# Keys projected turned in chunk pairs, with their rows brought back through HBM

## The chip, the cores and the metric

The kernel runs on one core of a Trainium2 chip. Its time is the device time of one execution in microseconds (us); the median of three runs stands for it. TensorE (PE, its weight loads PEld), VectorE (DVE), ScalarE (ACT), GpSimd (POOL) and the DMA queue of SyncE (SP) each run their own instructions in order and meet at semaphores.

## The reference

`x` is 4 sequences of 512 rows of 512 columns. For 16 heads of width 128 and 64 slots:

```
q, k = rope(x Wq'), rope(x Wk');  v, g = x Wv', x Wg';  s = clip(x Ws1' Ws2' + bs2)
es = exp(s);  enz = 1 / cumsum(es);  A = tril(q k' / sqrt(128))
ok = enz * (A es);  qv = softmax(ok);  W2 = tril((qv * enz) es');  o = W2 v
out = (rmsnorm(o) * silu(g)) Wo'
```

Then a layernorm of x plus `out`, a scaled linear layer with its residual, and a second layernorm. The causal sums over earlier rows are kept as states: es' k and es' v over all chunks so far.

## The kernel before, in words

**Tiling.** Four groups of four heads (HG) are the outer loop, the four sequences the next (a *batch* here), and four chunks of 128 rows, c = 0 to 3, the inner one: 64 steps, numbered i, with n = i + 1. A step finishes chunk i and projects for chunk n, and queries for chunk i + 2. At its start TensorE projects the queries for two heads and *two* chunks at a time, in turned form (head dimension on partitions): `project_q`, 24 matmuls of 256 columns, since the hidden states lie in pairs of chunks (`hs_hi`, `hs_lo`; every product is three matmuls of split operands). Keys, values and gates go one chunk at a time through `project` (line 1045), 12 matmuls of 512 columns each, with rows on partitions.

**The step on TensorE**, an order written out by hand in `step` (lines 1189 to 1357): query projection; `okT` (1221, and 1225 with the state); key projection into `bank_kg`; two transposes of `okT` (1245); slots (1254); value projection; then for c < 3 gate projection, transposes of `prob` (1271), four transposes of the new keys (`turn_k`, 1077), transposes of `es` (1087), W2 (1292, 1296), the states' sums (1330), o (1316), transposes of the state s1 (1338), scores of the next chunk (1103), the output projection of chunk i - 1 (`project_out`). For c = 3 the output projection comes right behind the `prob` transposes, and the gate projection behind W2; there are no states.

**Rope.** VectorE multiplies queries (771, 774) and keys (756, 762) by cosines and sines, GpSimd adds the halves (483, 488). Keys are so made as rows in `kv`, from which the states are summed; TensorE turns them and ScalarE copies them to `kT` for the scores.

**The trip of o.** The gated and normed o of chunk i - 1 is turned in 32x32 blocks by VectorE (`turn_blocks`, 841), written to HBM by four DMAs of SP (404), read back as `oT_raw` by one (407) when those have landed, split by ScalarE (`oT_hi`) and VectorE (`oT_lo`), and used by `project_out`. ScalarE works in its order: softmax exponential (672), `exp_s` (583), `oT_hi`, values out of PSUM.

**Weights.** For the last batch of a group (`last`) the next group's weights are loaded (one 1 MB DMA per matrix) and split into a high part (ScalarE) and a low part (VectorE; GpSimd for WK, 532).

Of the kernel before, what the change touches and what calls it, by code (L numbers as in the profile page):

```python
# [21 lines left out]
P = 128  # L22
# [24 lines left out]
for name, width in (("cos", CB * 64), ("sin", CB * 128), ("cos_q", T), ("sin_q", T), ("keep", P), ("identity", P), ("gnorm", 1), ("one", 1), ("u_own", 1), ("u_hi", 1), ("w_own", 1), ("w_hi", 1),  # L47
                    ("ws2", HEADS * M)):
    start = sum(stop - first for first, stop in SMALL.values())
    SMALL[name] = (start, start + width)  # L50
# [4 lines left out]
def gated_slot_attention_block(nc, hs_cols, hs_rows, w_groups, ws1, small_in, ffn_w, ffn_scale, ffn_bias, out):  # L55
    with ExitStack() as ctx:
# [13 lines left out]
        o_dram = nc.dram_tensor("o_scratch", (P, F), F32, kind="Internal").ap()  # L70
# [9 lines left out]
        small = sb("small_ops", SMALL_COLS)  # L80
        cos_t, sin_t, cos_q, sin_q, keep, ident, gn, one_row, u_of_own, u_of_hi, w_of_own, w_of_hi, ws2_raw = [small[:, a:b] for a, b in SMALL.values()]
# [10 lines left out]
        masked, o_sq, kT = [sb(n, F)[:, :] for n in ("masked", "o_sq", "kT")]  # L92
# [9 lines left out]
        qT = [sb(f"qT{s}", HG * 2 * P) for s in range(2)]  # L102
        rope_a, rope_b = sb("rope_a", F), sb("rope_b", F)
        esT = sb("esT", H)
# [8 lines left out]
        o_blocks, oT_raw = sb("o_blocks", F), sb("oT_raw", F)  # L113
# [44 lines left out]
        def quarters(t):  # L158
# [4 lines left out]
            (qT[0][:, 0:D], kv[0][:, 0:D], kv[1][:, 0:D], qT[0][:, D:2 * D]), (kT, kv[0][:, D:2 * D], kv[1][:, D:2 * D], o_sq), (gate[0], gate[1], masked, rope_a))]  # L163
# [4 lines left out]
        for name in ("first", "second"):  # L168
# [18 lines left out]
        w_hi_made, w_lo_made, wk_lo_made, wo_hi_made, wo_lo_made = [  # L187
            sem(n) for n in ("w_hi_made", "w_lo_made", "wk_lo_made", "wo_hi_made", "wo_lo_made")]
# [3 lines left out]
        kT_mm, pT_mm, ok_mm, oT_mm, s1_mm = [sem(n) for n in ("kT_mm", "pT_mm", "ok_mm", "oT_mm", "s1_mm")]  # L192
        s1_made, k_states_made = sem("s1_made"), sem("k_states_made")
        q_turned, q_summed, k_turned, k_summed = [sem(n) for n in ("q_turned", "q_summed", "k_turned", "k_summed")]
        kT_made, v_made, states_made, a_masked, w2_masked = [
            sem(n) for n in ("kT_made", "v_made", "states_made", "a_masked", "w2_masked")]
        th_made, gate_made, s_clipped, es_made, esT_made, cumsT_made = [
            sem(n) for n in ("th_made", "gate_made", "s_clipped", "es_made", "esT_made", "cumsT_made")]
        o_blocks_made, o_blocks_out, oT_in = [sem(n) for n in ("o_blocks_made", "o_blocks_out", "oT_in")]
        ok_scaled, ok_maxed, ok_shifted, prob_made, prob_summed, pT_made = [  # L200
# [22 lines left out]
        def out_is_late(c):  # L223

            return c < CB - 1
# [7 lines left out]
        def kT_bank(c):  # L233
            return bank_a if out_is_late(c) else bank_t
# [27 lines left out]
        def next_raw_in(m, g):  # L262

            return g * 3 + (2 if m == WK else 3) if SLOT[m] == 0 else g * 2 + (1 if m == WQ else 2)
# [5 lines left out]
                     [o_sq, o_gated[:, :], states[:, :], gate[1]]]  # L270
# [38 lines left out]
        def turned_blocks(t):  # L309
            return t[:, :].rearrange("p (a h x) -> p h a x", h=HG, x=32)  # L310
# [28 lines left out]

        def kv_of(slot, which):  # L340
            return kv[slot].rearrange("p (h e x) -> p h e x", e=2, x=P)[:, :, which, :]
# [7 lines left out]
        def _(sp):  # L349
# [22 lines left out]
            sp.dma_start(small[:, 0:TABLE_COLS], small_in[:, 0:TABLE_COLS]).then_inc(const_in, 16)  # L372
# [3 lines left out]
            sp.dma_start(small[:, TABLE_COLS:], small_in[:, TABLE_COLS:]).then_inc(ws2_in, 16)  # L376
# [7 lines left out]
            sp.wait_ge(k_mm, 1)  # L384
# [14 lines left out]

            def turn_o(j):  # L400
                sp.wait_ge(o_blocks_made, j)
                to = o_dram.rearrange("(b r) (a x) -> a r b x", r=32, x=P)
                for a in range(4):
                    sp.dma_start(to[a], o_blocks[32 * a:32 * a + 32, :].rearrange("r (b x) -> r b x", x=P)
                                 ).then_inc(o_blocks_out, 16)
                sp.wait_ge(o_blocks_out, 64 * j)
                sp.dma_start(oT_raw[:, :], o_dram).then_inc(oT_in, 16)

            def step(u, g, b, c, last, left):
# [19 lines left out]
                if c == 3 and last:  # L429
# [6 lines left out]
                if c == 1 and last:  # L436
                    sp.wait_ge(wo_hi_made, g + 1)
                    sp.wait_ge(wo_lo_made, g + 1)
                    load_w(WK, g + 1)
                if c == 2 and last:  # L440
                    w_split(g * 4 + 1, g * 3 + 1)
                    load_w(WV, g + 1)

# [3 lines left out]
                if not out_is_late(c):  # L447
                    store_part(i - 1)
                if c == 3 and last:
                    w_split(g * 4 + 4, g * 3 + 3)  # L450
                    load_w(WO, g + 1)
# [7 lines left out]
            sp.wait_ge(part_made, STEPS)  # L459
            sp.dma_start(x_dram[STEPS + CHUNKS], part[0][:, :]).then_inc(stored[0], 16)  # L460
# [10 lines left out]
        def _(pool):  # L471
# [14 lines left out]
            def k_sum(slot, n):  # L486
                pool.wait_ge(k_turned, n)
                pool.tensor_tensor(kv_of(slot, 0), per_head(rope_a[:, :]), per_head(rope_b[:, :]), ALU.add).then_inc(k_summed, 1)  # L488
# [4 lines left out]
            k_sum(0, 1)  # L493
# [24 lines left out]
            def step(u, g, b, c, last, left):  # L518
# [5 lines left out]
                if c % 2 and i + 4 <= STEPS:  # L524
                    hs_split(i + 3)
                if left:
                    k_sum((c + 1) % 2, done(u, c, 1))
                    if c % 2 and i + 4 <= STEPS:
                        hs_split(i + 4)
                    if last and c == 2:  # L530
                        pool.wait_ge(w_hi_made, g * 4 + 2)
                        pool.tensor_tensor(w_lo[WK][:, :], w_raw[SLOT[WK]][:, :], w_hi[WK][:, :].bitcast(F32),
                                           ALU.subtract).then_inc(wk_lo_made, 1)
# [15 lines left out]
        def _(act):  # L549
# [34 lines left out]

            def from_bank(dst, src, wait, n, made):
                act.wait_ge(wait, n)
                copy(dst, src).then_inc(made, 1)
# [20 lines left out]
            from_bank(kv_of(0, 1), per_head(bank_qv[:, :]), v_mm, 1, v_made)  # L608
            act.wait_ge(g_mm, 1)
            act.activation(gate[0][:, :], bank_kg[:, :], ACT.Tanh, scale=0.5).then_inc(th_made, 1)  # L610
            from_bank(esT[:, :], esT_acc, esT_mm, 1, esT_made)
            from_bank(kT[:, :], bank_t[:, :], kT_mm, 1, kT_made)
# [32 lines left out]
            def step(u, g, b, c, last, left):  # L645
                i, n = done(u, c), done(u, c, 1)
                if last and c == 3:
                    w_split(WV, next_raw_in(WV, g))
# [15 lines left out]
                if last and c == 3:  # L664
                    w_split(WG, next_raw_in(WG, g))
# [6 lines left out]
                act.activation(prob, prob, ACT.Exp).then_inc(prob_made, 1)  # L672
                if not left:
                    tick(2, 2)
                if left:
                    exp_s((c + 1) % 2, n)
# [6 lines left out]
                if left:  # L683
                    from_bank(kv_of((c + 1) % 2, 1), per_head(bank_qv[:, :]), v_mm, n, v_made)
                if last and c == 2:
                    w_split(WK, next_raw_in(WK, g))
# [4 lines left out]

                def turned_es():
                    act.wait_ge(w2_mm, i)
                    from_bank(esT[:, :], esT_acc, esT_mm, n, esT_made)

                def gate_and_k():
                    act.wait_ge(g_mm, n)
                    act.activation(gate[(c + 1) % 2][:, :], bank_kg[:, :], ACT.Tanh, scale=0.5).then_inc(th_made, 1)
                    from_bank(kT[:, :], kT_bank(c)[:, :], kT_mm, n, kT_made)

                def square_o():
                    act.wait_ge(o_mm, i)
                    act.activation(by_parity(o_sq[:, :]), paired(1), ACT.Square).then_inc(o_squared, 1)

                if out_is_late(c):
                    gate_and_k()
                    turned_es()
                    act.wait_ge(states_mm, carried(u, c))
                    copy(state_of(states, 0), state_of(bank_c, 0)).then_inc(k_states_made, 1)
                    copy(state_of(states, 1), state_of(bank_c, 1)).then_inc(states_made, 1)  # L710
                    square_o()
                    from_bank(s1[:, :], s1_acc, s1_mm, carried(u, c), s1_made)
                else:
                    if left:
                        turned_es()
                        gate_and_k()
                    else:
                        tick(3, 3)
                    square_o()
# [10 lines left out]
        def _(dve):  # L730
# [21 lines left out]
            def rotate(chunk, bank_in, turned, n):  # L752

                halves = "p (r x) -> p r x"
                x = bank_in[:, :].rearrange(halves, x=DK // 2)
                dve.tensor_tensor(rope_a[:, :].rearrange(halves, x=DK // 2), x,
                                  over_heads(cos_t[:, 64 * chunk:64 * chunk + 64], 2 * HG), ALU.mult)
                sins = sin_t[:, 128 * chunk:128 * chunk + 128]
                for half in range(2):
                    x = bank_in[:, :].rearrange("p (h e x) -> p h e x", e=2, x=DK // 2)[:, :, 1 - half, :]  # L760
                    y = rope_b[:, :].rearrange("p (h e x) -> p h e x", e=2, x=DK // 2)[:, :, half, :]
# [695 lines left out]
```

## Time and profile before

| | |
|---|---|
| median of 3 runs (lowest to highest) | 1430.35 us (1430.33 to 1430.42) |
| profiled execution | 1429.93 us |
| its span, first to last instruction | 1428.1 us |
| granted TensorE clock, mean | 0.998 |

Outside the span lie 1.83 us of the profiled execution, and that execution is 0.42 us under the median. Columns of rows: a line of code, engine, operation, the tile written and those read, shape, count, busy time; "idle before" is the time in which the engine had nothing running, with what ended it.

### The profile page before, as it was taken

What the parts mean: (1) busy time and instruction counts of PE and PEld (TensorE: products, weight loads), DVE (VectorE), ACT (ScalarE), POOL (GpSimd) and SP (SyncE); (2) the same over time, 40 slices, a digit from 0 to 9 for tenths busy, and PEclk for the clock granted to TensorE, in tenths of its full rate; (3) what the DMA queues carried; (4) which work ended last, traced back from release to release, by engine and by line L of the source; (5) the groups of instructions that cost most, each with busy time, mean ns of one, the idle gap of its engine ahead of it and who ended that gap; (6) DMA issues with size and microseconds to landing.
All of it is one profiled execution on the core that took longest, in us unless ns stands there. A gap on an engine that the chain in (4) does not pass through costs nothing.

```text
span 1428.1 us, 22753 instructions
## 1 busy us (share of the span) xinstructions
PE 1370.6 (96%) x8944; PEld 1134.3 (79%) x8944; DVE 1027.7 (72%) x1808; ACT 428.4 (30%) x857; POOL 443.6 (31%) x376
## 2 busy tenths in 40 slices
PE   7899999999999999999999999999999999999988
PEld 5788888788787878878778887887787788888766
DVE  6877776677876767667876766667777666767777
ACT  5322322233222322223332222223323222322346
POOL 2222232233332322223433222323432322232245
PEclk9999999999999999999999999999999999999999
DMA  6121221233221122123322212222321221222233
GB/s 247 31 67 57 62 75 55 91 101 111 89 75 53 61 74 74 52 89 134 106 65 67 74 53 67 75 78 93 126 91 58 75 68 52 67 67 84 87 126 118
DMA packets 83192, 117.47 MB, mean 82 GB/s; under 512 B 9232, under 2 KB 41616, under 8 KB 80784
## 3 DMA queue, kind: packets, MB, share of 16 engines
q1 hardware_dynamic: 80496, 111.32, 24.4%
q10 hardware_dynamic: 2592, 4.72, 0.9%
q8 instruction: 71, 1.16, 0.3%
q14 instruction: 33, 0.27, 0.1%
HBM read 78.52 MB, written 37.49 MB: 81 GB/s over the span
## 4 chain that ended last, share of the span: by engine, by line
PE 76%; DVE 16%; issue 3%; POOL 3%; DMA 1%; ACT 1%; SPq 0%; POOLq 0%; ACTq 0%; DVEq 0%
PE bank_kg L1045 21%; PE bank_t L1045 9%; PE bank_qv L1045 8%; PE bank_wo L1316 4%; PE bank_a L1045 4%; PE bank_qv L1062 3%; PE bank_qv L1065 3%; PE bank_qv L1064 3%; PE bank_c L1330 3%; PE bank_a L1103 3%; PE bank_wo L1292 3%; PE bank_wo L1221 2%; DVE rope_b L774 2%; DVE oT L732 2%; DVE w_lo L732 1%
## 5 line engine op out<-in xcount | busy, mean ns | idle before, releaser
L513 POOL TENSOR_TENSOR rms<-var,minus_half 128x4 f32<-128x4 f32 x64 | 65.1, 1018 | 511.4 <-DVE var L1016 511.4
L1045 PE MATMUL bank_kg<-w_hi,hs_hi 128*128 128x512 f32 x504 | 207.3, 411 | 2.2 <-DVE w_lo L732 2.2
L1045 PE MATMUL bank_kg<-w_hi,hs_lo 128*128 128x512 f32 x504 | 199.1, 395 | 0.0
L1045 PE MATMUL bank_kg<-w_lo,hs_hi 128*128 128x512 f32 x504 | 198.8, 394 | 0.0
L672 ACT ACTIVATE prob<-prob 128x256 f32<-128x256 f32 x64 | 26.7, 418 | 536.6 <-DVE prob L953 536.6
L483 POOL TENSOR_TENSOR qT<-rope_a,rope_b 128x512 f32<-128x512 f32 x64 | 82.6, 1291 | 247.8 <-DVE rope_b L774 247.8
L1062 PE MATMUL bank_qv<-hs_hi,w_hi 128*128 128x256 f32 x496 | 140.4, 283 | 0.7 <-issue 0.7
L1065 PE MATMUL bank_qv<-hs_hi,w_lo 128*128 128x256 f32 x496 | 138.5, 279 | 0.0
L1064 PE MATMUL bank_qv<-hs_lo,w_hi 128*128 128x256 f32 x496 | 138.5, 279 | 0.0
L1045 PE MATMUL bank_t<-wo_hi,oT 128*128 128x512 f32 x376 | 128.6, 403 | 0.0
L488 POOL TENSOR_TENSOR kv<-rope_a,rope_b 128x512 f32<-128x512 f32 x64 | 82.5, 1289 | 137.8 <-DVE rope_b L762 137.8
L1045 PEld LDWEIGHTS bank_kg<-w_hi,hs_hi 128*128 128x128 f32 x504 | 94.4, 187 | 32.5 <-issue 13.4
L823 DVE RECIPROCAL enzT<-cumsT 128x256 f32<-128x256 f32 x64 | 112.2, 1753 | 2.2
L1045 PEld LDWEIGHTS bank_kg<-w_hi,hs_lo 128*128 128x128 f32 x504 | 94.7, 188 | 23.2
L477 POOL TENSOR_TENSOR hs_lo<-hs_raw,hs_hi 128x512 fp32r<-128x512 f32 x63 | 96.6, 1533 | 43.6 <-ACT hs_hi L551 43.6
L1045 PEld LDWEIGHTS bank_kg<-w_lo,hs_hi 128*128 128x128 f32 x504 | 94.7, 188 | 19.3
L1045 PE MATMUL bank_qv<-w_hi,hs_hi 128*128 128x512 f32 x252 | 100.1, 397 | 4.5 <-DVE w_lo L732 4.5
L1045 PE MATMUL bank_qv<-w_hi,hs_lo 128*128 128x512 f32 x252 | 100.0, 397 | 0.0
L1045 PE MATMUL bank_qv<-w_lo,hs_hi 128*128 128x512 f32 x252 | 99.9, 396 | 0.0
L1062 PEld LDWEIGHTS bank_qv<-hs_hi,w_hi 128*128 128x128 f32 x496 | 93.2, 188 | 2.7 <-issue 0.9
L1064 PEld LDWEIGHTS bank_qv<-hs_lo,w_hi 128*128 128x128 f32 x496 | 92.9, 187 | 1.8
L1065 PEld LDWEIGHTS bank_qv<-hs_hi,w_lo 128*128 128x128 f32 x496 | 93.3, 188 | 0.0
(212 smaller groups left out, 3008.8 us busy)
## 6 DMA issues: line engine op xcount, KB each, us to landing
w_raw<-w_groups SPq DMA_DIRECT2D x16, 1024.0 KB, 5.3
x_scratch<-part SPq DMA_DIRECT2D x64, 256.0 KB, 2.0
hs_raw<-hs_cols SPq DMA_DIRECT2D x63, 256.0 KB, 3.2
o_scratch<-o_blocks SPq DMA_DIRECT2D x252, 64.0 KB, 1.8
oT_raw<-o_scratch SPq DMA_DIRECT2D x63, 256.0 KB, 2.7
part<-x_scratch SPq DMA_DIRECT2D x48, 256.0 KB, 3.0
part<-hs_rows SPq DMA_DIRECT2D x16, 256.0 KB, 3.0
w_raw<-x_scratch SPq DMA_DIRECT2D x16, 256.0 KB, 3.0
```

The costliest lines, as they stand in the source:

```text
L477: pool.tensor_tensor(in_pair(hs_lo, j), tiles_of(hs_raw[(j - 1) % 2][:, :]), in_pair(hs_hi, j).bitcast(F32), ALU.subtract).then_inc(hs_lo_ ...
L483: pool.tensor_tensor(qT[pair % 2][:, F * half:F * half + F], rope_a[:, :], rope_b[:, :], ALU.add).then_inc(q_summed, 1)
L488: pool.tensor_tensor(kv_of(slot, 0), per_head(rope_a[:, :]), per_head(rope_b[:, :]), ALU.add).then_inc(k_summed, 1)
L513: pool.tensor_tensor(rms[:, :], var[:, :], minus_half[:, :], ALU.pow).then_inc(rms_made, 1)
L732: return dve.tensor_tensor(dst, src, hi.bitcast(F32), ALU.subtract)
L823: dve.reciprocal(enzT[:, :], cumsT[slot][:, :])
L1045: mm = pe.matmul(dst, x, y, start=start and n == 0, stop=stop and n == 2, **kw)
L1062: pe.matmul(out_cols, w_hi[WQ][:, w_cols], hi, start=k == 0 and x == 0, stop=False, skip_group_check=True)
L1064: pe.matmul(out_cols, w_hi[WQ][:, w_cols], lo, start=False, stop=False, skip_group_check=True)
L1065: mm = pe.matmul(out_cols, w_lo[WQ][:, w_cols], hi, start=False, stop=k == KT - 1, skip_group_check=True)
L1103: mm = pe.matmul(bank_a[:, P * h:P * h + P], kT[:, P * h:P * h + P], qT_of(n, h), start=True, stop=True)
L1316: mm = pe.matmul(o_of(h), masked[:, head], kv[now][:, 2 * P * h + P:2 * P * h + 2 * P], start=False, stop=True, skip_group_check=True)
```

## The change

Keys are projected like queries: `project_turned` serves both, two heads and two chunks at a time, and a step projects keys for chunk i + 2. The rope on keys now works on the turned form and GpSimd's sum is `kT` itself, so the transposes on TensorE and ScalarE's copy of `kT` go. The rows of the keys, which only the states need (c < 3), come from `turn_k_blocks` (VectorE) and `turn_k` (SP), a second trip of the same form as that of o, ahead of it in both queues. Several orders change with it:

- TensorE: gate projection ahead of the `prob` transposes in all steps; states ahead of W2; scores right behind W2 (c = 3: ahead of it); output projection behind o for c < 3, ahead of o for c = 3.
- ScalarE: `oT_hi` ahead of `exp_s`. VectorE: `turn_blocks` of c = 0 behind `okT`, `mask_a` and the reciprocal (`invert_sums`) ahead of the gating of o, `make_gate` and `sum_es` ahead of `mask_w2`; `esT` has two buffers.
- Weights: WQ and WK are loaded at c = 0, WG and WV at c = 2 ahead of the trips; the low parts of WK and WG are made by GpSimd.
- Before the loop the keys of chunks 1 and 2 are both projected, and both rotated.

The core of the diff: helpers, SP's step, then the steps of VectorE, ScalarE and TensorE.

```diff
-            def project_q(n, dst, k):
+            def project_turned(m, n, dst):
...
+            def turn_k(n, slot):
+                sp.wait_ge(k_blocks_made, n)
+                for a in range(4):
+                    sp.dma_start(by_block(k_dram, a), rows_of_block(k_blocks, a)).then_inc(k_blocks_out, 16)
+                sp.wait_ge(k_blocks_out, 64 * n)
+                sp.dma_start(kv[slot][:, 0:F], k_dram).then_inc(k_in, 16)
...
-                if c and i > 2:
+                if i > 2:
                     store_part(i - 2)
+                if has_state(c):
+                    turn_k(carried(u, c), c % 2)
                 if i > 1:
                     turn_o(i - 1)
...
+            def turn_k_blocks(j, n):
+                dve.wait_ge(k_summed, 2 * ((j - 1) // 2) + 2)
+                if n > 1:
+                    dve.wait_ge(k_blocks_out, 64 * (n - 1))
+                dve.transpose(blocks_first(k_blocks[:, :]),
+                              of_chunk(kT, j).rearrange("p h (b x) -> p h b x", x=32)).then_inc(k_blocks_made, 1)
...
-                if i > 1:
-                    turn_blocks(i - 1)
+                if has_state(c):
+                    turn_k_blocks(i, carried(u, c))
...
+                if i > 1 and c:
+                    turn_blocks(i - 1)
...
                 dve.scalar_tensor_tensor(okT, okT_acc, SCALE, enzT[:, :], ALU.mult, ALU.mult).then_inc(ok_scaled, 1)
+                if i > 1 and not c:
+                    turn_blocks(i - 1)
...
-                if left:
-                    exp_s((c + 1) % 2, n)
...
                     from_bank(per_block(oT_hi), turned_blocks(oT_raw), oT_in, 16 * (i - 1), oT_hi_made)
                 if left:
-                    from_bank(kv_of((c + 1) % 2, 1), per_head(bank_qv[:, :]), v_mm, n, v_made)
+                    exp_s((c + 1) % 2, n)
+                    from_bank(all_v((c + 1) % 2), per_block(bank_qv[:, :]), v_mm, n, v_made)
...
-                    project(WK, bank_kg, n).then_inc(k_mm, 1)
+                    project_turned(WK, i + 2, bank_kg).then_inc(k_mm, 1)
...
-                def turn_k():
-                    pe.wait_ge(k_summed, n)
-                    transposes(kv[nxt], kT_bank(c), apart=2 * P).then_inc(kT_mm, 1)
...
+                if left:
                     pe.wait_ge(esT_made, i)
                     turn_es(nxt, n)
+                if has_state(c):
+                    pe.wait_ge(k_in, 16 * carried(u, c))
                     for h in range(HG):
+                        acc = bank_c[64 * (h % 2):64 * (h % 2) + 64, 2 * P * (h // 2):2 * P * (h // 2) + 2 * P]
+                        mm = pe.matmul(acc.rearrange("m (e a x) -> m e a x", e=2, x=32),
+                                       es[now][:, M * h:M * h + M], both_of(now, h),
                                        start=c == 0 and h < 2, stop=True, skip_group_check=True)
```

## Rows read from the trace of the kernel before

**Rows 1.** The page, part 1: busy time, share of the span, instructions.

```profile
PE 1370.6 (96%) x8944; PEld 1134.3 (79%) x8944; DVE 1027.7 (72%) x1808; ACT 428.4 (30%) x857; POOL 443.6 (31%) x376
```

**Rows 2.** Busy time per engine over one batch: PE, PEld, DVE, ACT, POOL, clock.

```profile
865.60:948.30 82.70, 81.35 (x538) 67.64 (x538) 56.78 (x101) 20.89 (x46) 23.57 (x20) 1.00 0.21 64
```

**Rows 3.** Waits of TensorE and of SP's queue: us in total, times, longest.

```profile
PE bank_a L1045 <- DVE oT L732: 19.5, 16, 3.0
PE bank_wo L1245 <- DVE okT L943: 4.2, 16, 0.3
...
SPq L407 <- DMA o_scratch<-o_blocks: 97.6, 63, 3.1
```

**Rows 4.** Timeline of TensorE, one batch from its c = 0 on.

```profile
874.11 1.13 PE L1103 MATMUL bank_a<-qT,kT 128*128 128x128 f32 x8
...
875.00 0.36 PE L1062 MATMUL bank_qv<-hs_hi,w_hi 128*128 128x256 f32 x1
...
888.10 0.60 PE L1077 MATMUL bank_a<-small_ops,kv 128*128 128x128 f32 x4
888.54 0.38 PE L1087 MATMUL bank_e<-small_ops,es 128*128 128x128 f32 x2
...
895.39 0.28 PE L1062 MATMUL bank_qv<-hs_hi,w_hi 128*128 128x256 f32 x1
...
898.10 0.28 PE L1065 MATMUL bank_qv<-hs_hi,w_lo 128*128 128x256 f32 x1
...
908.83 0.38 PE L1087 MATMUL bank_e<-small_ops,es 128*128 128x128 f32 x2
...
946.82 0.38 PE L1271 MATMUL bank_t<-small_ops,prob 128*128 128x128 f32 x2
948.32 0.50 PE L1045 MATMUL bank_a<-wo_hi,oT 128*128 128x512 f32 x1 [1.13 <-DVE oT L732]
```

**Rows 5.** The chain that ended last, in order of time: start, us, what (gate projection).

```profile
885.24 2.80 PE bank_kg L1045 x12
```

**Rows 6.** Timeline of VectorE in that c = 0: variance, block turn, rope of the queries.

```profile
876.21 0.16 DVE L1016 SCALAR_TENSOR_TENSOR var<-sum_sq,eps_sum 128x4 f32<-128x4 f32 x1
...
878.68 0.71 DVE L841 STREAM_TRANSPOSE o_blocks<-o_gated 128x512 f32<-128x512 f32 x1 [1.71 <-POOL o_gated L515]
...
879.99 1.39 DVE L774 TENSOR_TENSOR rope_b<-bank_qv,small_ops 64x512 f32<-64x512 f32 x2
```

**Rows 7.** Timeline of SP's queue in that c = 0: the trip of o.

```profile
879.42 1.77 SPq L404 DMA_DIRECT2D o_scratch<-o_blocks  x4
882.55 0.34 SPq L407 DMA_DIRECT2D oT_raw<-o_scratch  x1
```

**Rows 8.** Timeline of ScalarE in that c = 0: exp_s, then oT_hi.

```profile
884.87 0.42 ACT L583 ACTIVATE es<-s_clip 128x256 f32<-128x256 f32 x1 [1.17 <-DVE s_clip L804]
885.33 0.63 ACT L551 ACTIVATE oT<-oT_raw 128x512 fp32r<-128x512 f32 x1
```

**Rows 9.** Timeline of all engines before the loop.

```profile
10.24 0.61 PE L1145 MATMUL bank_qv<-part,w_raw 128*128 128x128 f32 x4
...
15.60 3.60 PE L1131 MATMUL bank_kg<-w_raw,part 128*128 128x512 f32 x8
...
28.74 0.41 DVE L732 TENSOR_TENSOR ws_split<-ws_raw,ws_split 128x256 fp32r<-128x256 f32 x1
...
31.12 1.27 POOL L477 TENSOR_TENSOR hs_lo<-hs_raw,hs_hi 128x512 fp32r<-128x512 f32 x1 [3.46 <-ACT hs_hi L551]
```

**Rows 10.** Timelines of VectorE, GpSimd and TensorE around changes of group.

```profile
1015.71 2.71 DVE L820 TENSOR_TENSOR_SCAN cumsT<-ones,cumsT,esT 128x128 f32<-128x128 f32 x2
...
1013.22 4.54 POOL L532 TENSOR_TENSOR w_lo<-w_raw,w_hi 128x2048 fp32r<-128x2048 f32 x1 [2.31 <-ACT w_hi L551]
...
612.86 0.50 PE L1045 MATMUL bank_a<-wo_hi,oT 128*128 128x512 f32 x1 [1.13 <-DVE oT L732]
...
782.86 0.50 PE L1045 MATMUL bank_a<-wo_hi,oT 128*128 128x512 f32 x1 [1.13 <-DVE oT L732]
```

More of the change, by code:

```diff
@@ L269, in gated_slot_attention_block @@
                      [kv[1][:, 0:F], kv[1][:, F:2 * F], qT[1][:, 0:F], qT[1][:, F:2 * F]],
-                     [o_sq, o_gated[:, :], states[:, :], gate[1]]]
+                     [w2_and_sq, o_gated[:, :], states[:, :], gate[1]]]
         def first_cols(k):
@@ new lines, in step @@
+                if i > 1:
+                    lo(per_block(oT_lo), turned_blocks(oT_raw), per_block(oT_hi), oT_hi_made, i - 1, oT_lo_made)
+                if i == 1:
+                    first_lo(WG, 2, 4)
+                if c == 1 and b == 0:
+                    dve.wait_ge(wo_hi_made, g + 1)
+                    dve.scalar_tensor_tensor(wo_lo[:, :], w_raw[0][:, :], gn, wo_hi[:, :].bitcast(F32),
+                                             ALU.mult, ALU.subtract).then_inc(wo_lo_made, 1)
+                if last and c == 1:
+                    w_split(WQ, g * 4 + 1)
@@ L1010, in step @@
+                mask_w2(i)
+                if left:
+                    mask_a(n)
+                    invert_sums((c + 1) % 2, n)
+                else:
+                    x1T_split(2, 2)
+                    add_part(STEPS - 1, bank_t)
                 dve.wait_ge(o_squared, i)
@@ L1036, in _ @@
             tick(5, 1)
-            last_part()
+            add_part(STEPS, bank_a)
             last_phase(dve, 4, tick, begin=6, before=2 * LAST)
@@ L1231, in step @@
                     turn_x1(1, 1)
-                if left:
+                if i + 2 <= STEPS:
                     pe.wait_ge(gate_made, i)
-                    if last and c == CB - 1:
+                    if i == 1:
+                        pe.wait_ge(k_turned, 2)
+                    if last and c == 2:
+                        pe.wait_ge(w_hi_made, g * 4 + 2)
                         pe.wait_ge(wk_lo_made, g + 1)
@@ L1320, in step @@
-                if out_is_late(c):
-                    project_gate()
-                    turn_prob()
-                    turn_k()
+                pe.wait_ge(prob_made, i)
+                if i > 2:
+                    pe.wait_ge(part_made, i - 2)
+                for r in range(2):
+                    mm = pe.transpose(bank_t[:, P * r:P * r + P], prob[:, P * r:P * r + P], ident)
+                mm.then_inc(pT_mm, 1)
+                if left:
                     pe.wait_ge(esT_made, i)
@@ L1332, in step @@
                                        start=c == 0 and h < 2, stop=True, skip_group_check=True)
                     mm.then_inc(states_mm, 1)
-                    o_products()
+                elif left:
+                    scores(n)
+                pe.wait_ge(pT_made, i)
+                pe.wait_ge(esT_made, i)
+                if left:
+                    pe.wait_ge(s_clipped, n)
+                for h in range(HG):
+                    rows, at = slice(64 * (h % 2), 64 * (h % 2) + 64), slice(P * (h // 2), P * (h // 2) + P)
+                    mm = pe.matmul(w2_of(h), esT[now][rows, at], pT[rows, at], start=True, stop=True)
@@ L1335, in step @@
+                if c:
+                    for h in range(HG):
+                        rows, at = slice(64 * (h % 2), 64 * (h % 2) + 64), slice(P * (h // 2), P * (h // 2) + P)
+                        mm = pe.matmul(o_of(h), pT[rows, at], s2_of(h), start=False, stop=False,
+                                       skip_group_check=True)
+                mm.then_inc(w2_mm, 1)
+                if has_state(c):
+                    scores(n)
                     pe.wait_ge(k_states_made, carried(u, c))
@@ L1339, in step @@
                     mm.then_inc(s1_mm, 1)
[L1340 to L1357 removed]
+                else:
+                    project_out()
+                if not left:
+                    turn_x1(2, 2)
+                pe.wait_ge(w2_masked, i)
+                for h in range(HG):
+                    head = slice(P * h, P * h + P)
+                    mm = pe.matmul(o_of(h).rearrange("t (a x) -> t a x", x=32), w2_and_sq[:, head], v_of(now, h), start=False, stop=True,
+                                   skip_group_check=True)
+                mm.then_inc(o_mm, 1)
+                if has_state(c):
+                    project_out()
             def ws2_cols(g, next_group):
```

427 lines of the change are left out of this document (170 added, 257 removed).

## The prediction

> **What bounds the kernel now.** I read the page first: TensorE is busy 96% of the span, VectorE 72%, GpSimd 31% [rows 1]. A busy matmul may still wait, so I read one ordinary batch next: 82.70 us, TensorE busy in 81.35 of them at a granted clock of 1.00 [rows 2]. That is the bound, and its order of instructions is dense; what is left to win is work taken off TensorE and the few waits on its own list. That list is short: 16 waits for `oT`, 19.5 us, and 16 for `okT`, 4.2 us [rows 3], one of each per batch. The timeline places them: at c = 3 the output projection starts at 948.32 where the `prob` transposes before it went out at 946.82 [rows 4]; at c = 0 the gated o comes late because it is the last thing that c = 3 makes. So the change must be judged by TensorE's instruction list, and by whether each thing that TensorE asks for has come by then.
>
> **What TensorE is rid of.** The four key transposes take from 888.10 to 888.54, 0.44 us a step [rows 4]; 1.76 a batch. The keys' 12 matmuls of 512 columns become 24 of 256, the same columns in all; the queries' 24 go out in 2.71 us from first to last [rows 4], 0.118 each, so 2.83, where 12 of the plain form go out in 2.80 [rows 5]. The turned form costs between nothing and 0.1 more; I take these 0.03 a step, +0.12 a batch. The wait at c = 3: 1.50 us lie between 946.82 and 948.32, of which the two transposes need 0.22 (half of four); 1.28 goes, because gate projection, `es`, scores and W2 now stand in between and `oT` is long there. The wait for `okT` at c = 0 (4.2/16 = 0.26) goes too, since `turn_blocks` no longer stands ahead of the rope there. Together 1.76 + 1.28 + 0.26 - 0.12 = 3.18 us a batch.
>
> The states and o now read keys and values in pieces of 32 columns. No row shows TensorE reading such pieces; VectorE reads `o_gated` and writes blocks in them at 0.71 us per 512 columns [rows 6], no more than half of the 1.39 for two plain ones. I take nothing; at half speed the two groups (about 1.0 us each) would cost some 118 us over the run. I give that 3% and leave it outside the range. A gain I see no reason for.
>
> **What VectorE gets.** The rope in turned form needs two instructions of 512 columns on half the partitions, 1.39 for both, where the rows took two of 256: at that pace 0.7 more a step; and a block turn of 0.71 at c < 3 [rows 6]. 0.7 + 0.53 on average is 1.2 us a step, 5 a batch, on an engine that is idle for some 26 of 82.7 us [rows 2]: hidden, if no deadline breaks. Without that cover each us that the softmax chain is late costs a us; between 0 and 5 a batch, and I take nothing, since the chain below keeps its times.
>
> **The new deadline at c = 0.** This is the step that decides. `exp_s` on ScalarE now stands behind `oT_hi`, so TensorE's transposes of `es` wait for the trip of o. Count from the moment TensorE leaves o of c = 3 (now 874.11, the scores' start; after the change the query projection starts there). The normed o is there 4.57 later (878.68, when the block turn starts at once) [rows 4, 6]. After the change VectorE is then in the rope: variance done at 2.26 (876.21 + 0.16) [rows 6], `add_part` to 2.9, the keys' block turn to 3.5 (about 0.7 each), rope and `okT` 2.4 more, 5.9; the block turn of o ends at 6.6. On SP the keys' trip starts at 3.5. First write to read-back issue takes 3.13 (879.42 to 882.55) [rows 7], then 0.4 for the issue: SP is free at 7.05, after 6.6. The second trip: read-back issue at 10.2, and ScalarE starts `oT_hi` 2.78 later (882.55 to 885.33), at 13.0 [rows 7, 8]. `exp_s` follows by 0.5 and takes 0.42: 13.9. TensorE asks for it at 888.54 - 875.00 = 13.54 now [rows 4]; less 0.44, 0.26 and plus 0.03: 12.87. So it waits 1.1, and about 0.3 more, since `tanh`, `sum_es` and W2's mask are pushed back behind it: 1.4 a batch. Bounds: 0.8 if the first trip does not hold the second, 3.5 if both are as slow as the slowest (SP waits 1.55 on average for the writes, 3.1 at most [rows 3]; 1.36 in the trip shown).
>
> At c = 1 and 2 the same sum runs from the query projection: variance 0.2 ahead of it (the reciprocal now stands between mask and gating), normed o 2.3 behind that, 2.1, key turn to 1.5, SP free of it at 5.05, `oT_hi` at 10.95, `exp_s` done at 11.9; TensorE asks at 908.83 - 895.39 = 13.44, less 0.41: 13.03 [rows 4]. Slack 1.1; nothing. The keys are back at 7.4, and the states want them at 13.3: nothing; if the cover went, each us late is a us. c = 3 has no key trip.
>
> A batch: -3.18 + 1.4 = -1.78, times 16: -28.5 us.
>
> A rule of the Trainium skill speaks against the change: the page "VectorE: DVE Perf Modes", section "Rules for kernel authors", says to turn 128x128 on TensorE where the result may go to PSUM, as VectorE turns only 32x32 blocks. The rows price TensorE's turn at 0.44 us on the engine that bounds; by the rule the detour is the dearer way, and the sum would end near the slower rival below. I hold with the row, as TensorE is the full engine.
>
> **Before the loop.** Keys in turned form: the queries' passage shows 5.36 us for three of four parts (10.24 to 15.60) [rows 9], so 7.15 instead of 3.6: all behind it on TensorE is some 3.6 later, and with it the last pieces VectorE makes (28.74 becomes 32.3). Then the second rope, 2.07, GpSimd's second sum, 1.29, and only then its two splits of hidden states, the last of which ends now at 32.39 (31.12 + 1.27): 32.3 + 2.07 + 1.29 + 2 x 1.3 = 38.3. +5.9, because the first step's queries need it (0 if those splits were early, 7 at most). At the end, step 63 has neither query nor key projection, so TensorE reaches `es` at about 9.6 and meets the trip at 11.9; with VectorE's ticks ahead of `pT` I estimate +2.5 there, +1 in step 64: +3.5.
>
> **Changes of group**, three. Now two batches with a change between take 170.00 (612.86 to 782.86) against 2 x 82.70 = 165.40: 4.6 each [rows 2, 10]. After: GpSimd makes two low parts of 4.54, and while one runs VectorE's scans of two SBUF inputs stand still (2.71 for the pair at 1015.71; GpSimd ran until 1017.76) [rows 10]: I take +1.5, between 0 and 4.5. At c = 1 WQ's low part stands ahead of `pT`: +0.4 over now. At c = 2 ScalarE splits WV and WG, 2048 columns each, ahead of the states' copies: at the pace of `oT_hi` (0.63 for 512) [rows 8] 2.5 each, of which I estimate that 1.9 of the two is not covered. Two loads of 1 MB each, four times the size of a trip's read-back, stand ahead of the key trip: +0.6, between 0 and 4. Sum +4.4, times 3: +13.2 (0 to 31).
>
> **Sum.** 1428.1 - 28.5 + 5.9 + 3.5 + 13.2 = 1422.2 of span; + 1.83 outside it + 0.42 to the median: 1424.4, so 1424.
>
> **Rivals.** *Slower: the two trips hold each other up.* Writes of o go out while the keys' read-back is still landing. Each us by which `oT` comes later costs 16 us at c = 0, and 32 more beyond the slack of 1.1 at c = 1 and 2. Against it: SP's wait is short in most trips though a 256 KB store goes out just ahead; for it: the mean (1.55) is above the usual 1.36. At 0.4 us late it ends the gain; at 1.5, 16 x 1.5 + 32 x 0.4 = 37: 1461; at 1.0, 1440. This is also what the skill's rule above would make of it.
>
> *No change: group changes and the start eat it.* With both low parts meeting VectorE's scans (4.5) and the loads ahead of the trips (3), each change costs 9 instead of 4.4: +14, 1438; with half of that, 1431.
>
> *Faster by more:* no new wait at c = 0, as the trips are quicker, or gate, mask and scan find their place: 1424 - 22 = 1402; with free group changes, 1389.
>
> *The change does nothing* cannot be: the transposes are gone from the list.
>
> **How the numbers follow.** Chances: the forecast's case 0.40, with a range of its own of 1412 to 1434; faster by more 0.22; the slower rival 0.24; no change 0.11; the pieces of 32 columns 0.03. About 0.2% (2.9 us, so 1427.5 to 1433.2) is what measuring this kernel can tell from no change. Of the forecast's case I put 0.28 below that band, 0.06 in it, 0.06 above, of the third rival's 0.06 in it and 0.05 above. Faster 0.28 + 0.22 = 0.50; same 0.12; slower 0.06 + 0.05 + 0.24 + 0.03 = 0.38. Leaving out 0.1 at each end, half of the faster rival below and the worse part of the slower one above: 1393 to 1452.
>
> **What would show it.** In the profile after: no transposes of keys; 24 key matmuls at 0.118; no wait for `oT` ahead of the output projection; a wait of 1 to 2 us ahead of the `es` transposes once a batch, ended by ScalarE's `exp_s`, and before it ScalarE waiting for the DMA of `oT_raw`. Wrong if that wait is absent, if it is there at c = 1 and 2, if the first query projection of the loop starts before 36, or if an ordinary batch is not 80 to 82 us.

## The result, and the profile after

| | before | after |
|---|---|---|
| median (lowest to highest), us | 1430.34 (1430.16 to 1430.42), 4 runs | 1472.72 (1469.86 to 1475.36), 4 runs |
| profiled span, us | 1428.1 | 1468.3 |
| granted TensorE clock, mean | 0.998 | 0.979 |

The ratio is 1.030, with an interval of 1.027 to 1.032: slower, and outside the range that was given. Where the 40.2 us of span went, by the starts of the `okT` products in the two timelines of TensorE:

| stretch | before to after, us |
|---|---|
| up to the first step's `okT` | +6.6 |
| batches 1 to 3 | -3.5 |
| three batches with a change of group, each with the batch behind it | +8.3, +9.5, +5.0 |
| six other batches | -1.1 |
| steps 61 to 64, up to the last `okT` | +11.4 |
| behind it | +3.9 |

TensorE's busy time hardly moved against [rows 1], although key transposes are gone: page, part 1, of the kernel after.

```profile
PE 1367.9 (93%) x9476; PEld 1171.5 (80%) x9476; DVE 1069.1 (73%) x1853; ACT 386.2 (26%) x793; POOL 457.7 (31%) x379
```

Its waits, against [rows 3] (us in total, times, longest; first SP's queue, then TensorE):

```profile
SPq L420 <- DMA o_scratch<-o_turning: 106.0, 63, 3.5
SPq L427 <- DMA k_scratch<-k_blocks: 67.0, 48, 3.1
...
PE bank_e L1081 <- ACT es L607: 40.6, 27, 3.4
PE bank_wo L1313 <- DVE pT L1002: 15.9, 10, 4.5
PE bank_wo L1335 <- DVE w_and_sq L859: 9.7, 3, 3.8
PE bank_wo L1243 <- DVE okT L959: 5.2, 3, 2.2
PE bank_e L1325 <- ACT states L575: 3.4, 3, 1.4
```

The wait for `oT` that stood first in [rows 3] is gone at every c = 3 (1.4 us of it are left behind the last step), and one for `es`, the slots' exponential, stands in its place, twice as large. One c = 0 shows how it is made. TensorE's timeline, against [rows 4]:

```profile
907.07 0.38 PE L1291 MATMUL bank_t<-small_ops,prob 128*128 128x128 f32 x2
909.32 0.41 PE L1081 MATMUL bank_e<-small_ops,es 128*128 128x128 f32 x2 [1.87 <-ACT es L607]
909.66 1.08 PE L1300 MATMUL bank_c<-kv,es 128*64 128x256 f32 x8
910.67 0.72 PE L1313 MATMUL bank_wo<-pT,esT 64*128 64x128 f32 x8
```

SP's queue in that c = 0, against [rows 7]: the trip of the keys, then that of o.

```profile
898.24 1.81 SPq L425 DMA_DIRECT2D k_scratch<-k_blocks  x4
901.37 0.34 SPq L427 DMA_DIRECT2D kv<-k_scratch  x1
901.75 1.86 SPq L418 DMA_DIRECT2D o_scratch<-o_turning  x4
905.42 0.34 SPq L420 DMA_DIRECT2D o_turning<-o_scratch  x1
```

VectorE there, against [rows 6]: block turns of keys and of o, then the low part of o and the probabilities `pT`.

```profile
897.51 0.70 DVE L845 STREAM_TRANSPOSE k_blocks<-kT 128x512 f32<-128x512 f32 x1
...
900.57 0.70 DVE L855 STREAM_TRANSPOSE o_turning<-o_gated 128x512 f32<-128x512 f32 x1
...
908.90 0.69 DVE L744 TENSOR_TENSOR oT<-o_turning,oT 128x512 fp32r<-128x512 f32 x1 [3.11 <-ACT oT L575]
909.51 0.42 DVE L1002 TENSOR_TENSOR pT<-bank_t,enzT 128x256 f32<-128x256 f32 x1
```

ScalarE, against [rows 8]:

```profile
908.24 0.63 ACT L575 ACTIVATE oT<-o_turning 128x512 fp32r<-128x512 f32 x1 [3.10 <-DMA o_turning<-o_scratch]
908.77 0.40 ACT L607 ACTIVATE es<-s_clip 128x256 f32<-128x256 f32 x1
```

The trip of o starts 0.48 us after its block turn (901.75 - 901.27), as SP is held until then by the keys', and takes 3.67 us from first write to read-back issue (3.13 in [rows 7]), its writes going out while the keys' read-back is landing. Over all c = 0 the medians are 0.49 and 3.70. ScalarE idles 3.10 us for it with `es` next in its list.

The second thing to see is the clock. Windows of the kernel after: span, busy time of PE, PEld, DVE, ACT and POOL, clock, DMA share, GB/s. First a whole ordinary batch, against [rows 2]; then 3.8 us from shortly before the end of the `es` wait in step 37 and in step 49.

```profile
894.60:975.90 81.30, 79.43 (x574) 68.67 (x572) 59.77 (x103) 18.45 (x41) 23.65 (x20) 1.00 0.37 111
...
826.00:829.80 3.80, 3.38 (x18) 1.94 (x18) 2.48 (x5) 1.91 (x5) 0.00 (x0) 0.55 0.05 17
...
1083.50:1087.30 3.80, 3.55 (x32) 2.77 (x33) 3.25 (x7) 2.25 (x7) 0.00 (x0) 1.00 0.01 2
```

Both steps waited alike for `es` (2.04 and 2.02 us). In the first the clock fell behind the wait to half, 1.2 GHz, 18 matmuls went out where 32 did in the other, and the step took 23.21 us against 21.66. Read in windows of 1 us each, the kernel before has two such stretches and the kernel after fifteen; the sum of (1 - clock) over them within the span is 2.5 us before and 30.9 after. The last stretch of each lies behind TensorE's last matmul and costs nothing; without it 1.7 and 29.0 are left, the most that the clock can have cost.

### The profile page after: what moved, and what is told of

It is laid out like the page before. It is cut to its first block, busy times and chain, and to the rows that moved or that the text cites. A ratio compares the mean times of both kernels' runs of the same rounds, so it can differ in the third digit from the quotient of the medians.

```text
span 1468.3 us, 24100 instructions
## 1 busy us (share of the span) xinstructions
PE 1367.9 (93%) x9476; PEld 1171.5 (80%) x9476; DVE 1069.1 (73%) x1853; ACT 386.2 (26%) x793; POOL 457.7 (31%) x379
## 3 DMA queue, kind: packets, MB, share of 16 engines
q1 hardware_dynamic: 115056, 136.11, 30.9%
q8 instruction: 75, 1.23, 0.4%
## 4 chain that ended last, share of the span: by engine, by line
PE 60%; DMA 15%; DVE 9%; SPq 6%; ACT 4%; issue 4%; POOL 1%; POOLq 0%; DVEq 0%; ACTq 0%
PE bank_t L1043 12%; PE bank_kg L1043 7%; PE bank_qv L1043 6%; DMA o_turning<-o_scratch 6%; DMA o_scratch<-o_turning 5%; PE bank_a L1097 4%; DMA k_scratch<-k_blocks 4%; PE bank_wo L1335 4%; SPq L418 3%; PE bank_wo L1313 3%; SPq L425 3%; PE bank_c L1300 3%; PE bank_kg L1061 2%; PE bank_qv L1061 2%; PE bank_qv L1064 2%
## 5 line engine op out<-in xcount | busy, mean ns | idle before, releaser
L1043 PE MATMUL bank_t<-wo_hi,oT 128*128 128x512 f32 x504 | 176.3, 411 | 0.0
L1061 PE MATMUL bank_kg<-hs_hi,w_hi 128*128 128x256 f32 x496 | 145.4, 293 | 0.0
L1064 PE MATMUL bank_kg<-hs_hi,w_lo 128*128 128x256 f32 x496 | 138.7, 280 | 0.0
L1063 PE MATMUL bank_kg<-hs_lo,w_hi 128*128 128x256 f32 x496 | 138.5, 279 | 0.0
L498 POOL TENSOR_TENSOR qT<-rope_a,rope_b 128x512 f32<-128x512 f32 x64 | 83.2, 1300 | 170.3 <-DVE rope_b L772 170.3
L504 POOL TENSOR_TENSOR kT<-rope_a,rope_b 128x512 f32<-128x512 f32 x64 | 82.8, 1294 | 138.7 <-DVE rope_b L772 138.7
L1043 PEld LDWEIGHTS bank_t<-wo_hi,oT 128*128 128x128 f32 x504 | 96.9, 192 | 21.7 <-issue 0.2
L1043 PE MATMUL bank_kg<-w_hi,hs_hi 128*128 128x512 f32 x252 | 99.6, 395 | 2.7 <-DVE w_lo L744 2.7
L1061 PEld LDWEIGHTS bank_kg<-hs_hi,w_hi 128*128 128x128 f32 x496 | 93.0, 187 | 10.6 <-issue 10.6
L1043 PE MATMUL bank_kg<-w_hi,hs_lo 128*128 128x512 f32 x252 | 99.8, 396 | 0.0
L1043 PE MATMUL bank_t<-wo_lo,oT 128*128 128x512 f32 x252 | 99.6, 395 | 0.0
```

What stands on the lines that cost most here:

```text
L498: pool.tensor_tensor(qT[pair % 2][:, F * half:F * half + F], rope_a[:, :], rope_b[:, :], ALU.add).then_inc(q_summed, 1)
L504: pool.tensor_tensor(kT[pair % 2][:, F * half:F * half + F], rope_a[:, :], rope_b[:, :], ALU.add).then_inc(k_summed, 1)
L1043: mm = pe.matmul(dst, x, y, start=start and n == 0, stop=stop and n == 2, **kw)
L1061: pe.matmul(out_cols, w_hi[m][:, w_cols], hi, start=k == 0 and x == 0, stop=False, skip_group_check=True)
L1063: pe.matmul(out_cols, w_hi[m][:, w_cols], lo, start=False, stop=False, skip_group_check=True)
L1064: mm = pe.matmul(out_cols, w_lo[m][:, w_cols], hi, start=False, stop=k == KT - 1, skip_group_check=True)
```

## The experiments

Each ratio is to runs of the kernel before that were made beside the experiment: median 1430.96 us for the first four, 1433.64 for the last four.

**ScalarE's order alone.** `exp_s` goes back ahead of the high part of o.

```diff
+                if left:
+                    exp_s((c + 1) % 2, n)
                 if i > 1:
...
                     from_bank(per_block(oT_hi), turned_blocks(oT_raw), oT_in, 16 * (i - 1), oT_hi_made)
                 if left:
-                    exp_s((c + 1) % 2, n)
                     from_bank(all_v((c + 1) % 2), per_block(bank_qv[:, :]), v_mm, n, v_made)
```

> ScalarE's exponential of the slots goes back ahead of the high part of o; nothing else differs from the changed kernel. In the profile after, TensorE waits 40.6 us in 27 places for this exponential. Theory 1 (everything that stands behind the trip of o is late, and the exponential is only the first of it): the probabilities pT come next, because VectorE makes them behind the low part of o. In the c = 0 shown they start at 909.51 and W2 at 910.67, so W2 could go out about 0.6 us earlier and no more: 16 x 0.6 = 10 us, and with fewer falls of the clock 1455 to 1465; the wait reappears as W2 waiting for pT, about 1.4 us at each c = 0. Theory 2 (the exponential alone was the fault, as the prediction's step had it): the 40.6 us go, and the clock falls that follow the longer ones: 1424.

Measured 1460.6 us (1455.8 to 1467.3), 1.022 of before (1.018 to 1.026). Theory 1: no wait for `es` is left, and `pT` is waited for, where `es` (40.6) and `pT` (15.9) together took 56.5:

```profile
PE bank_wo L1314 <- DVE pT L1003: 46.2, 25, 4.9
```

The chain in one c = 0 is the trip, oT_hi (896.45), oT_lo, `pT`, W2; timelines of VectorE and of TensorE:

```profile
897.11 0.69 DVE L745 TENSOR_TENSOR oT<-o_turning,oT 128x512 fp32r<-128x512 f32 x1 [3.21 <-ACT oT L575]
897.72 0.42 DVE L1003 TENSOR_TENSOR pT<-bank_t,enzT 128x256 f32<-128x256 f32 x1
```

```profile
898.19 0.71 PE L1314 MATMUL bank_wo<-pT,esT 64*128 64x128 f32 x8 [1.39 <-DVE pT L1003]
```

**Everything out from behind the trip.** For c < 3 ScalarE makes oT_hi behind the copy of `esT` (`split_o` is the code quoted above), VectorE makes oT_lo (`low_oT`) behind `mask_w2`; for c = 3 both stay.

```diff
+                if not has_state(c):
+                    split_o()
                 if left:
                     exp_s((c + 1) % 2, n)
...
                     from_bank(esT[(c + 1) % 2][:, :], esT_acc, esT_mm, n, esT_made)
...
+                if has_state(c):
+                    split_o()
...
                 mask_w2(i)
+                if has_state(c):
+                    low_oT()
```

> For c < 3 ScalarE makes the high part of o behind the copy of esT, and VectorE its low part behind W2's mask, so that only the output projection waits for the trip. Theory 1 (all that stands behind the trip is late): the waits for the exponential go, 40.6 us, and of the 14 stretches at half clock those that begin at c = 0 (about 1.5 us each, five or six of them): 1472.7 - 40.6 - 8 = 1424, between 1418 and 1432; what is left is the group changes, the start and the end. Theory 2 (the exponential alone): no more than the kernel with the exponential put first. Theory 3 (two trips make o late for the output projection too): a wait of about 1 us there, once a batch, 1440.

Measured 1399.0 us (1397.9 to 1401.9), 0.977 of before (0.975 to 0.979). Theory 1, and more than it asked for: 74 us off the kernel after. Between the two profiled spans (1468.3 and 1400.1) lie 68.2; 40.6 of them are the `es` waits, 11.7 those for `pT` (15.9 to 4.2), 3.4 those for the states, and the clock gives back up to 10.6 (30.9 to 20.3). The remaining 2 are not assigned. One ordinary batch (columns as above), TensorE never idle:

```profile
863.39:942.62 79.23, 79.23 (x571) 68.68 (x570) 59.03 (x104) 18.39 (x41) 23.60 (x21) 1.00 0.37 114
```

The waits that are left of those above lie in the changes of group and at the end:

```profile
PE bank_wo L1347 <- DVE w_and_sq L865: 11.0, 3, 3.7
...
PE bank_wo L1255 <- DVE okT L965: 5.3, 3, 2.3
```

**The low parts of the weights behind the scans.** The kernel after, with a wait on GpSimd at c = 1, and the same for WG at c = 2.

```diff
                     if last and c == 1:
+                        pool.wait_ge(cumsT_made, 2 * (i + 1))
                         low_part(WK, g * 4 + 2, wk_lo_made)
```

> GpSimd begins the low parts of WK (c = 1) and WG (c = 2) of the next group only when VectorE's running sums of that step are done; all else is the changed kernel. Theory 1: at c = 1 of the last batch the two scans took 5.15 us beside GpSimd's low part where they take 0.85 in an ordinary step, so o waits 3.8, 3.8 and 2.2 us for W2's mask. With the scans first these 9.7 us go, and the stretch at half clock behind each (about 1.5): 1472.7 - 14 = 1459. Rival: the low parts then end later and hold GpSimd's norm of o and TensorE's key projection at c = 2, so the time goes there: 1470 to 1476.

Measured 1471.1 us (1468.2 to 1477.4), 1.029 of before (1.026 to 1.032): no gain; my theory fell. Its first half holds. In the kernel after the two running sums (VectorE's timeline) stand still beside GpSimd's low part, and TensorE waits for W2's mask:

```profile
329.29 5.15 DVE L822 TENSOR_TENSOR_SCAN cumsT<-ones,cumsT,esT 128x128 f32<-128x128 f32 x2
334.35 0.66 DVE L859 TENSOR_TENSOR w_and_sq<-bank_wo,small_ops 128x512 f32<-128x512 f32 x1
...
329.52 4.63 POOL L509 TENSOR_TENSOR w_lo<-w_raw,w_hi 128x2048 fp32r<-128x2048 f32 x1
...
335.07 2.08 PE L1335 MATMUL bank_wo<-kv,w_and_sq 128*128 128x128 f32 x8 [3.77 <-DVE w_and_sq L859]
```

With the wait the sums take 0.94 and that stall is gone. But SP issues two 1 MB loads as soon as the low part is done, and the key blocks, no longer late themselves, now follow 1.6 us behind (SP's timeline of this experiment):

```profile
337.36 1.07 SPq L366 DMA_DIRECT2D w_raw<-w_groups  x2
...
338.95 2.18 SPq L425 DMA_DIRECT2D k_scratch<-k_blocks  x4
347.12 0.34 SPq L427 DMA_DIRECT2D kv<-k_scratch  x1
```

The key trip takes 8.2 us from first write to read-back issue. In that step of the kernel after 7.7 us lay between the loads (334.18) and the trip (341.86), which took 3.2. So o waits behind it, and TensorE waits 4.4, 4.4 and 5.3 us for `es` at c = 2 of the three changes. TensorE's waits are still 6.4 us shorter in all (93.9 to 87.5, counting those over 0.15 us); but the clock takes 7.1 more (30.9 to 38.0). So it is neither theory as written: the time went to a DMA queue and to the clock, not to GpSimd's norm.

The Trainium skill, "SBUF — State Buffer", section "SBUF: two separate sides", says that a VectorE operation with two SBUF inputs and a GpSimd operation that reads SBUF exclude each other for a whole instruction. The trace agrees: 5.15 us for the sums beside a low part of 4.63 that began 0.23 later, 0.85 without one.

**Without the key writes.** SP leaves out the four writes and reads rows of the hidden states in the place of the keys, so the states are not those of the keys; VectorE's wait for the writes goes too.

```diff
             def turn_k(n, slot):
                 sp.wait_ge(k_blocks_made, n)
-                for a in range(4):
-                    sp.dma_start(by_block(k_dram, a), rows_of_block(k_blocks, a)).then_inc(k_blocks_out, 16)
-                sp.wait_ge(k_blocks_out, 64 * n)
-                sp.dma_start(kv[slot][:, 0:F], k_dram).then_inc(k_in, 16)
+                sp.dma_start(kv[slot][:, 0:F], hs_rows[slot]).then_inc(k_in, 16)
...
-                if n > 1:
-                    dve.wait_ge(k_blocks_out, 64 * (n - 1))
```

> The four writes of the key blocks to HBM are left out, and rows of the hidden states are read in the place of the keys, in one DMA of the same size as the read-back; the states are therefore not those of the keys. VectorE still turns the blocks. Theory 1 (the trip of o is late because its block turn stands behind okT, and the key trip adds little): at c = 0 the trip of o starts at its block turn's end, 0.5 us earlier, and takes 3.1 instead of 3.7 us; the wait for the exponential falls from about 2 to 1 us: 16 us and some of the clock falls, 1450 to 1458. Rival (the two trips hold each other up): without the key writes the waits for the exponential vanish: 1424.

Measured 1425.8 us (1422.7 to 1427.0), 0.996 of before (0.994 to 0.997). In time the rival is right: 47 us come back, not 15 to 23. In the step of c = 0 theory 1 is: the waits for `es` fall to a median of 0.77 us (0.42 to 1.90) and do not vanish, because the block turn is still late. The hold and the slow writes of the second trip were thus worth about 1.1 us at each c = 0; with it went all waits for `es` at c = 1 and 2, and the clock's stretches fell from fifteen to eight. SP's timeline, one c = 0, and the waits:

```profile
876.55 1.78 SPq L418 DMA_DIRECT2D o_scratch<-o_turning  x4
879.65 0.34 SPq L420 DMA_DIRECT2D o_turning<-o_scratch  x1
```

```profile
PE bank_e L1076 <- ACT es L604: 13.7, 15, 1.9
```

**The same without anything behind the trip.** The last edit on top of the second experiment.

> The version in which the two parts of o are made late, with the four writes of the key blocks left out and rows of the hidden states read in the place of the keys; the states are not those of the keys. On the changed kernel this took 47 us off. Theory 1 (the traffic costs time only through what stands behind the trip of o): with nothing behind it but the output projection, taking the writes away changes nothing: 1395 to 1400. Rival (two trips at a time cost time by themselves, in the other transfers or in TensorE's operands): again some 20 to 47 us less, 1352 to 1380.

Measured 1397.6 us (1397.0 to 1399.1), 0.976 of before (0.974 to 0.978), against 1399.0 with the writes: theory 1. The same traffic that cost 47 us costs next to nothing once only the output projection waits for o.

**The block turn of c = 0 early again,** on the kernel after.

```diff
-                if i > 1 and c:
+                if i > 1:
                     turn_blocks(i - 1)
...
-                if i > 1 and not c:
-                    turn_blocks(i - 1)
```

> The changed kernel with one part undone: at c = 0 VectorE turns the blocks of o ahead of the rope of the queries again, as in the other steps. Theory 1 (the queue decides: SP is held by the key trip until 901.71 in the c = 0 shown, the block turn ends at 901.27): the trip of o starts no earlier than 0.4 us before, while the rope and okT come 1.8 us later, so TensorE waits about 1.4 us for okT in each c = 0 besides most of the old wait for the exponential, which shrinks by what okT now takes: 1473 to 1490. Rival (the late block turn is what makes o late): the trip starts 1.3 us earlier, 1.3 x 16 = 21 us and some clock falls: 1445.

Measured 1465.5 us (1461.7 to 1467.5), 1.024 of before (1.021 to 1.026). The queue decides, as theory 1 says. Timelines of VectorE and of SP:

```profile
894.45 0.71 DVE L855 STREAM_TRANSPOSE o_turning<-o_gated 128x512 f32<-128x512 f32 x1 [1.09 <-POOL o_gated L538]
```

```profile
896.52 0.34 SPq L427 DMA_DIRECT2D kv<-k_scratch  x1
896.90 1.87 SPq L418 DMA_DIRECT2D o_scratch<-o_turning  x4
```

The blocks lie ready from 895.16 to 896.90. Two waits replace the one, for `okT` and for `es`, and a batch is as long as before the edit (81.14 us against 81.30):

```profile
PE bank_wo L1241 <- DVE okT L959: 19.7, 18, 1.9
PE bank_e L1079 <- ACT es L607: 18.6, 21, 3.2
```

The size was missed: I expected 1473 or more, and it is 7 us under the kernel after. The two waits at c = 0 come to 24.5 us over the run where `es` alone took 30.5, and in smaller pieces. The clock fell at no c = 0 that had the `okT` wait of 1.23 us (twelve of them), and less over the run (twelve stretches, 24.2 us, against fifteen, 30.9).

**The low parts moved,** on the second experiment; `low_of_k` makes WK's on VectorE, and GpSimd's of WK goes.

```diff
-                    w_split_half(WV, g * 4 + 3, 0)
+                    w_split(WV, g * 4 + 3)
...
-                if last and c == 3:
-                    w_split_half(WV, g * 4 + 3, 1)
+                if last and c == 1:
+                    w_split(WQ, g * 4 + 1)
...
-                    w_split(WQ, g * 4 + 1)
+                    low_of_k(g)
```

> Built on the version in which the two parts of o are made late. For the next group's weights VectorE makes the low part of WQ behind okT of c = 1, that of WK ahead of pT of c = 1 (GpSimd no longer does), and that of WV in one piece ahead of the block turn of c = 3. Theory 1 (the group changes cost what they do because GpSimd's low part holds VectorE's running sums, 5.09 instead of 0.85 us): W2's mask comes in time, the wait of 3.67 us and the stretch at half clock behind it go in each of three changes, in whose place pT is some 0.7 us late; the wait of 1.43 us for WV's low part at c = 3 goes too. Each change 6 to 7 us shorter: 1399 - 19 = 1380, between 1376 and 1386. Rival (VectorE has no room for 4.6 us of low parts in that step): pT comes 2 us or more late and the time stays within 5 us of 1399.

Measured 1386.0 us (1384.2 to 1389.5), 0.968 of before (0.965 to 0.971): theory 1 at its slow end. The sums take 0.95 us again, the wait for W2's mask is gone, `pT` is 0.85 us late in each change and `okT` 0.75 at its c = 3, and a batch with a change takes 82.5 to 83.2 us where the second experiment had 86.6 to 87.2.

**The end,** on top of that: values projected ahead of the `okT` transposes in step 63.

```diff
+                if left == 1:
+                    pe.wait_ge(v_made, i)
+                    project(WV, bank_qv, n).then_inc(v_mm, 1)
                 pe.wait_ge(ok_scaled, i)
```

> The first kernel of this set, and in step 63 TensorE projects the values of the last chunk ahead of the transposes of okT instead of behind the slots. Theory 1: step 63 has neither query nor key projection, so nothing stands between okT's products and its transposes and the 2.33 us in which VectorE makes okT are waited out; with 2.80 us of value projection there the wait goes: 2.3 us, with the clock fall behind it 3 to 4 us under the first kernel of this set. Rival: the wait moves to the transposes of es or prob, which then have 2.8 us less ahead of them: no change.

Measured 1384.4 us (1383.7 to 1385.3), 0.967 of before (0.965 to 0.969). The wait for `okT` (2.33) goes, but the transposes of s1 then wait 1.26 us for the states, and step 63 is 0.63 us shorter (17.46 to 16.83): mostly the rival. The two runs' spreads overlap, so a gain over the kernel before it is not shown. Both beat the kernel before the change by over 3%.

## Why the prediction was wrong, point by point

The step that failed is the new deadline at c = 0: the second trip was counted as long as a first one, which gave a wait of 1.4 us a batch where 2.03 were measured, and none at c = 1 and 2, where 6.6 us were; and each wait was priced at its own length, though TensorE's clock fell behind many, for which the sum has no term (up to 27 us). The end of the run, estimated by +3.5, is the other large miss.

**TensorE's savings: right.** 3.18 us a batch were predicted; with no wait in the way a batch is 79.23 against 82.70, so 3.47. Neither key transposes nor the `oT` wait of c = 3 are there (of the 16 waits for `oT` counted as one a batch, one lay behind the last step, which changes no term). Key projection goes out in 2.93 us with its 24 matmuls.

**Pieces of 32 columns: nothing, as taken.** The median matmul of the states takes 379 ns and that of o 275 ns, both before and after.

**VectorE's added work: hidden**, as the 79.23 shows.

**The new deadline at c = 0: the right place, too small.** The chain is the one worked out. In the c = 0 shown, counted from the query projection (894.60), the block turn of o ends at 6.67 (6.6 predicted), its trip starts at 7.15 (7.05), and TensorE asks for `es` at 12.85 (12.87); but the read-back is issued at 10.82 (10.2) and `es` is done at 14.57 (13.9). So the term that was mis-sized is the second trip: 3.13 were counted and 3.67 measured. Over 15 batches the wait is 2.03 us on average (0.91 to 3.40), not 1.4, though within the bounds of 0.8 and 3.5; the second trip's median is 3.70 and that of its hold 0.49, for which 0.45 was counted, with holds up to 2.09. Its slower rival had this mechanism, the two trips holding each other up, with a chance of 0.24. Taking the key writes away shows that it was worth 47 us in all. The slack of 1.1 at c = 1 and 2 mostly held: 6.6 us of waits for `es` in ten of those steps up to step 60, where the prediction said that there should be none. Ordinary batches so took 81.3 to 84.4 us, not 80 to 82.

**What has no term in the sum: the clock.** Every wait was priced at its own length. But TensorE's clock fell behind many of the longer ones, up to 1.7 us each time and 3.4 at the end. This is the largest thing that the prediction left out: 27 us at most over the run (29.0 - 1.7). Of the ten falls between the first and the sixty-first step three stand at an `es` wait of c = 0 and six in the changes of group or the batch behind, at waits for `pT` (1.44 and 1.50) and for W2's mask. Why of two waits of 2.0 us one brings a fall and the other none is open.

**Changes of group: about the right waits.** Predicted +4.4 each, 13.2; the mask (9.7) and the states (3.4) give 13.1, those for `pT` and weights being about what they were before. That the sum fits is luck: the scans were to cost 1.5 a change and the mask's wait is 3.2, ScalarE's splits were to cost 1.9 and the states' wait is 1.1. The falls behind them come on top.

**Start and end.** +6.6 for +5.9 at the start. The path described gives 5.0 of it: the first query projection starts at 37.53 where it started at 32.49. The rest is for the most part the clock, at half for 3.4 us from 37.9 on, so that the size came out nearer than the term was. The last batch and what follows gave +15.3 for +1.7. There `es` (6.2 us), `pT` (7.5, with 4.5 in step 64) and `okT` (3.2) are each waited for, and three stretches at half clock give up 3.4 each.

Together: the stretch from the first to the sixty-first step was to give -13.5 and gave +18.3. Of the 31.8 between, 6.9 are longer waits at c = 0, 6.6 those at c = 1 and 2, at most 15 the ten clock falls against one (1.71 each), and -4.4 the better savings; some 7 stay open.

**The rule that spoke against the change** (the Trainium skill, "VectorE: DVE Perf Modes", section "Rules for kernel authors": 128x128 is turned on TensorE where PSUM will do). The time went its way, but what stood behind the trip decided it: with the order of ScalarE and VectorE alone altered, the kernel with the detour is 2.3% faster than the one that turned keys on TensorE at 0.44 us a step, 28 over the run. TensorE's new order is in that gain as well, by which the waits for `oT` and `okT` went, some 25 us by the prediction's terms. No run has that order with the turns on TensorE, so what the detour by itself is worth is not shown.

## What to carry to other kernels

A long transfer is harmless to the engine that takes it up only if nothing urgent is queued behind: what waits for it belongs at the latest place that its own user allows, on every engine in the chain, since moving one item only hands the wait to the next. Price a long wait on TensorE at more than its length, as the clock may fall behind it; the one run that split such a wait in two had fewer falls. Moving an operation to spare one engine also moves the transfers that its end releases.

## What the runs showed of the hardware that was not expected

- **The clock behind waits.** Sum of (1 - clock) over the stretches below full clock within the span; each row includes one behind TensorE's last matmul, which costs nothing:

| kernel | stretches | us |
|---|---|---|
| before | 2 | 2.5 |
| after | 15 | 30.9 |
| ScalarE's order alone | 13 | 28.9 |
| everything out from behind the trip | 9 | 20.3 |
| low parts behind the scans | 16 | 38.0 |
| without the key writes | 8 | 15.9 |
| block turn early again | 12 | 24.2 |
| low parts moved | 4 | 10.5 |

- **Small writes beside a read-back.** At c = 0 the four writes of o's trip took 3.70 us (median) from the first issue to the read-back while a 256 KB read was landing, 3.11 before and 3.14 with that read gone out 3 us earlier; behind two 1 MB loads the keys' took 8.2 to 9.5 in the three changes of that run, 3.14 in the median step.
